# A quantile graph layer on one core: loads and first list reordered, pair folds joined into 512 columns

**Profiler page.** The page is one execution under the profiler, slowest core; times in us unless marked ns, Lnnn a source line. Parts: engine busy times, 40 slices in busy tenths (PEclk is TensorE's granted clock), DMA queues, the critical chain, the costliest instruction groups (busy, mean ns, idle before and its releaser), DMA issues.

```text
span 586.5 us, 10949 instructions
## 1 busy us (share of the span) xinstructions
PE 427.7 (73%) x3523; PEld 303.9 (52%) x3523; DVE 449.2 (77%) x1803; ACT 278.0 (47%) x842; POOL 377.1 (64%) x389
## 2 busy tenths in 40 slices
PE   3486969680064877839898767839798699987995
PEld 1273737370052554627675446536576467755674
DVE  3689998999999399999996189799999978842100
ACT  5566373734065725452527635212536826376332
POOL 5005777777777777777777787777777777740000
PEclk9997867686565877768777879687787787976978
DMA  8975975786114466672122361321412151112002
GB/s 276 272 285 147 142 240 170 193 144 208 25 22 25 23 170 203 185 196 55 25 24 22 27 203 27 60 53 33 23 26 25 21 99 24 25 20 53 20 0 40
DMA packets 56962, 56.20 MB, mean 96 GB/s; under 512 B 41284, under 2 KB 43204, under 8 KB 56900
## 3 DMA queue, kind: packets, MB, share of 16 engines
q1 hardware_dynamic: 12612, 35.77, 17.9%
q0 software_dynamic: 11008, 11.29, 17.0%
q10 hardware_dynamic: 33280, 8.39, 6.6%
HBM read 49.13 MB, written 6.29 MB: 95 GB/s over the span
## 4 chain that ended last, share of the span: by engine, by line
DVE 44%; PE 39%; ACT 8%; issue 4%; DMA 3%; SPq 2%; ACTq 0%; DVEq 0%
PE ps L1229 9%; DVE arena L768 8%; DVE arena L777 7%; PE ps L1250 5%; ACT arena L1024 5%; PE ps L1254 5%; DVE onehot L587 5%; PE ps L1169 4%; DMA adj_ring<-in_adj 3%; PE ps L1277 3%; PE ps L1269 3%; PE ps L1270 3%; PE ps L1257 2%; ACT parts L1040 2%; PE ps L1275 2%
## 5 line engine op out<-in xcount | busy, mean ns | idle before, releaser
L533 POOL DMA_INDIRECT arena<-table,nidx x344 | 369.2, 1073 | 144.4 <-issue 104.5
L1229 PE MATMUL ps<-arena,ident 128*128 128x128 f32 (+1 forms) x280 | 80.1, 460 | 59.0 <-ACT arena L1024 58.9
L768 DVE TENSOR_TENSOR arena<-arena 128x128 f32<-128x128 f32 (+1 forms) x416 | 110.4, 310 | 15.3 <-DMA arena<-table,nidx 9.7
L777 DVE TENSOR_TENSOR arena<-arena 128x128 f32<-128x128 f32 (+1 forms) x392 | 103.5, 306 | 1.2
L1229 PEld LDWEIGHTS ps<-arena,ident 128*128 128x128 f32 x280 | 60.6, 282 | 77.5 <-issue 44.5
L1024 ACT ACTIVATE arena<-arena,wgt 128x64 f32<-128x64 f32 x352 | 85.3, 336 | 30.7 <-DVE arena L777 30.7
L951 ACT ACTIVATE signs<-adj_ring,below 128x1024 f16<-128x1024 f32 x64 | 73.1, 1149 | 12.1 <-DMA adj_ring<-in_adj 11.4
L1250 PE MATMUL ps<-onehot,parts 128*128 128x256 f16 x256 | 42.0, 319 | 13.8 <-issue 9.9
L1157 PE MATMUL ps<-signs,eyes 128*128 128x256 f16 x256 | 50.9, 336 | 0.0
L1059 ACT ACTIVATE o_sb<-ps 128x256 f32<-128x256 f32 x32 | 12.3, 383 | 79.7 <-PE ps L1257 79.7
L587 DVE TENSOR_SCALAR onehot<-descend,srec 128x1024 f16<-128x1024 f16 x64 | 26.2, 479 | 29.4 <-PE ps L1257 29.4
(11 more groups left out here) (161 smaller groups left out, 621.3 us busy)
## 6 DMA issues: line engine op xcount, KB each, us to landing
adj_ring<-in_adj SPq DMA_DIRECT2D x64, 512.0 KB, 5.2
arena<-table,nidx POOLq DMA_INDIRECT x344, 2.8
table<-xh ACTq DMA_DIRECT2D x8, 256.0 KB, 2.7
h_rows<-xh ACTq DMA_DIRECT2D x8, 256.0 KB, 3.4
xr<-in_x ACTq DMA_DIRECT2D x8, 256.0 KB, 3.8
out<-yb ACTq DMA_DIRECT2D x8, 256.0 KB, 3.9
xh<-in_x SPq DMA_DIRECT2D x1, 256.0 KB, 3.0
table<-padrow SPq DMA_DIRECT2D x8, 0.2 KB
```

Source lines behind the costliest of these rows:

```text
L533: pool.indirect_dma_start(out=wires(g, k)[:, s, r * len(GROUPS[g]) + i, :], out_offset=None, in_=tables[b][:, :], in_offset=bass.IndirectO ...
L768: mins.append(note(nc.vector.tensor_tensor(G[:, mn, :, :], G[:, sa, :, :], G[:, sb_, :, :], ALU.min)))
L777: last = note(nc.vector.tensor_tensor(G[:, mx, :, :], G[:, sa, :, :], G[:, sb_, :, :], ALU.max), sorted_ready if (depth, j) == ends else None)
L1229: last = nc.tensor.matmul(bank[:, fill:fill + n, :], ident[:, :], G[:, where[r], :, :], start=first and r == 0, stop=False, skip_group_che ...
```

**Timings so far.**

| | before |
|---|---|
| median of 3 executions | 589.05 us (586.54 to 590.78) |
| profiled execution, its own time | 588.19 us |
| its span in the profile | 586.5 us |
| PE (TensorE) busy | 427.7 us, 73% |
| DVE (VectorE) busy | 449.2 us, 77% |
| ACT (ScalarE) busy | 278.0 us, 47% |
| POOL (GpSimd) busy | 377.1 us, 64% |
| DMA rate, first three slices of 14.7 us | 276, 272, 285 GB/s |
| chain that ended last | DVE 44%, PE 39%, ACT 8%, issue 4%, DMA 3% |

**Computes.**

```python
h = relu(layernorm(x))                               # x: (8, 1024, 64)
nb = (adj > 0) & ~eye;  m = nb.sum(-1)               # adj: (8, 1024, 1024), about 4 neighbours a node
skip = where(m > 10, (m + 1) // 2, 1)
removed = nb & (skip > 1) & ((rank_in_row + 1) % skip == 0)
valid = adj_with_self & ~(removed | removed.T)
agg = sum(w * quantile(h over valid, tau) for tau, w in [(.25, .25), (.5, .5), (.75, .25)])
y = relu((h + agg) @ W1 + b1) @ W2 + b2
out = x + y * mask
```

**Change tried.** On the load queue, four adjacency tiles are issued before the small weights instead of two, and `x` of graphs 1 to 7 is issued behind tile 11 instead of ahead of tile 8 and its ring mates. In the first list, three of four pairs (`EARLY`) are folded and read before the row sums are complete; `statistics(1)` goes from inside `list_rows(0)` to behind `list_sorted(0)`; the square root of `normalise(0)` goes between the fourth and the fifth sign. In every list `top_hot` is made right behind `onehot`, ahead of the remaining pairs and of `res`. A pair's two tiles are folded by five products of 512 columns instead of ten of 256, behind one wait for both signs; the key row is doubled for it.

```diff
+    EARLY = PAIRS - 1
-        key_rows = sb("key_rows", [2, NF], FP16)
+        key_rows = sb("key_rows", [2, 2, NF], FP16)
 (sync)
-            load_adj(0)
-            load_adj(1)
+            for c in range(NRING):
+                load_adj(c)
             sp.dma_start(mask8[:, :], ...
...
-            for c in range(2, NT // CH):
-                if c == T // CH:
+            for c in range(NRING, NT // CH):
+                if c == T // CH + NRING:
                     sp.wait_ge(x_in, 16)
                     sp.dma_start(xh[:, T:NT, :], x_t[:, T:NT, :]).then_inc(x_in, 16)
                 load_adj(c)
 (vector, list_rows)
+                if b == 0:
+                    for i in range(EARLY):
+                        top_entries(i)
                 dve.wait_ge(signed, (b + 1) * T)
...
-                for i in range(PAIRS // 2):
-                    top_entries(i)
+                if b >= 1:
+                    for i in range(PAIRS // 2):
+                        top_entries(i)
...
                 for t in range(T):
                     hot = make_hot(use, t, posd[:, t:t + 1])
+                dve.wait_ge(*hot)
+                for q in range(FOLD):
+                    note(nc.vector.tensor_scalar(top_hot[:, q, :, :], onehot[:, :, 0:P], ...), top_hot_ready)
+                for i in range(EARLY if b == 0 else PAIRS // 2, PAIRS):
+                    last_ent = top_entries(i)
                 dve.wait_ge(high_ready, b + 1)
...
                 note(nc.vector.scalar_tensor_tensor(res[:, :, :], ...), res_ready)
-                for i in range(PAIRS // 2, PAIRS):
-                    last_ent = top_entries(i)
-                dve.wait_ge(*hot)
-                for q in range(FOLD):
-                    note(nc.vector.tensor_scalar(top_hot[:, q, :, :], onehot[:, :, 0:P], ...), top_hot_ready)
...
-                if b + 1 < B:
+                if 0 < b < B - 1:
                     statistics(b + 1)
 (vector, list steps)
                     list_sorted(i)
+                    if i == 0:
+                        dve.wait_ge(low_ready, 1)
+                        statistics(1)
 (scalar)
-            signs_of(0, 0, T)
+            signs_of(0, 0, T // 2)
+            deviations(0)                  # the square root that normalise(0) began with
+            signs_of(0, T // 2, T)
             normalise(0)
 (tensor, fold_pair)
-                for s in range(2):
-                    t = b * T + 2 * i + s
-                    pe.wait_ge(signed, t + 1)
-                    nc.tensor.matmul(fold_ps[:, u % 2, s, :], ones_h[0:2, :], key_rows[:, :], start=True, stop=False)
-                    for q in range(FOLD):
-                        last = nc.tensor.matmul(fold_ps[:, u % 2, s, :], eyes[:, q, :],
-                                                signs[:, t % NSIGN, q * NF:(q + 1) * NF],
-                                                start=False, stop=q == FOLD - 1)
+                t = b * T + 2 * i
+                pe.wait_ge(signed, t + 2)
+                at = t % NSIGN
+                nc.tensor.matmul(fold_ps[:, u % 2, :, :], ones_h[0:2, :], key_rows[:, :, :], start=True, stop=False)
+                for q in range(FOLD):
+                    last = nc.tensor.matmul(fold_ps[:, u % 2, :, :], eyes[:, q, :],
+                                            signs[:, at:at + 2, q * NF:(q + 1) * NF],
+                                            start=False, stop=q == FOLD - 1)
                 last.then_inc(folded, 1)
 (tensor, list steps)
-                    for pair in range(ahead.get(i, 0), PAIRS // 2):
+                    before_count = EARLY if i == 0 else PAIRS // 2
+                    for pair in range(ahead.get(i, 0), before_count):
                         fold_pair(i, pair)
```

More of the change, by code:

```diff
@@ L480, in _ @@
             pool.memset(eyes[:, :, :], 0.0).then_inc(pool_step, 1)
-            pool.memset(key_rows[:, :], 0.0).then_inc(pool_step, 1)
+            pool.memset(key_rows[:, :, :], 0.0).then_inc(pool_step, 1)
             pool.memset(tri[:, :], 1.0).then_inc(pool_step, 1)
@@ L491, in _ @@
                                    channel_multiplier=1).then_inc(consts_made, 1)
-            pool.iota(key_rows[0:1, :], [[-1, NF]], base=NF, channel_multiplier=0,
+            pool.iota(key_rows[0:1, :, :], [[0, 2], [-1, NF]], base=NF, channel_multiplier=0,
                       allow_small_or_imprecise_dtypes=True).then_inc(pool_step, 1)
             pool.wait_ge(pool_step, 7)
-            pool.affine_select(out=key_rows[:, :], in_=key_rows[:, :], compare_op=ALU.is_equal,
-                               fill=float(512 * ((1 << FOLD) - 1)), base=0, pattern=[[0, NF]],
+            pool.affine_select(out=key_rows[:, :, :], in_=key_rows[:, :, :], compare_op=ALU.is_equal,
+                               fill=float(512 * ((1 << FOLD) - 1)), base=0, pattern=[[0, 2], [0, NF]],
                                channel_multiplier=1).then_inc(consts_made, 1)
@@ L604, in list_rows, with top_entries @@
                 cut = slice(b * T, (b + 1) * T)
+                def top_entries(i):
+                    u = unit_no(b, i)
+                    dve.wait_ge(folded, u + 1)
+                    note(nc.vector.max(ent[:, 2 * i, :], fold_ps[:, u % 2, 0, :]))
+                    return note(nc.vector.max(ent[:, 2 * i + 1, :], fold_ps[:, u % 2, 1, :]), fold_free)
+                if b == 0:
+                    for i in range(EARLY):
+                        top_entries(i)
                 dve.wait_ge(signed, (b + 1) * T)
@@ L635, in list_rows @@
                     hot = make_hot(use, t, posd[:, t:t + 1])
+                dve.wait_ge(*hot)
+                for q in range(FOLD):
+                    note(nc.vector.tensor_scalar(top_hot[:, q, :, :], onehot[:, :, 0:P], float(512 << q), None,
+                                                 ALU.mult), top_hot_ready)
+                for i in range(EARLY if b == 0 else PAIRS // 2, PAIRS):
+                    last_ent = top_entries(i)
                 dve.wait_ge(high_ready, b + 1)
@@ L640, in list_rows @@
                                                     ALU.mult, ALU.subtract), res_ready)
-                for i in range(PAIRS // 2, PAIRS):
-                    last_ent = top_entries(i)
-                dve.wait_ge(*hot)
-                for q in range(FOLD):
-                    note(nc.vector.tensor_scalar(top_hot[:, q, :, :], onehot[:, :, 0:P], float(512 << q), None,
-                                                 ALU.mult), top_hot_ready)
                 dve.wait_ge(*last_ent)
@@ L957, in signs_of, with deviations @@
                         sign(b * T + i)
-            def normalise(b):
+            def deviations(b):
                 cut = slice(b * T, (b + 1) * T)
@@ L962, in normalise @@
                 act.activation(var[:, cut], var[:, cut], ACT.Sqrt).then_inc(std_ready, 1)
+            def normalise(b):
+                cut = slice(b * T, (b + 1) * T)
                 act.wait_ge(shift_ready, b + 1)
@@ L1104, in _ @@
                     if i + 1 < B:
+                        deviations(i + 1)
                         normalise(i + 1)
@@ L1165, in fold_top @@
                 pe.wait_ge(top_hot_ready, FOLD * (b + 1))
-                nc.tensor.matmul(fold_ps[:, u % 2, 0, :], ones_h[0:2, :], key_rows[:, :], start=True, stop=False)
+                nc.tensor.matmul(fold_ps[:, u % 2, 0, :], ones_h[0:2, :], key_rows[:, 0, :], start=True, stop=False)
                 for t in range(T):
@@ L1298, in _ @@
                     count_degrees(i)
-                    for pair in range(PAIRS // 2, PAIRS):
+                    for pair in range(before_count, PAIRS):
                         fold_pair(i, pair)
```

**After the run.** Run time went down by 0.57%.

The changed kernel takes 583.44 us (median of 9 executions, 581.72 to 584.21); the kernel before, run on the same chip, takes 586.54 us. The ratio is 0.9943 with a 95% interval of 0.9918 to 0.9967: 3.1 us faster by the medians, 3.3 us by the ratio, a gain of 0.3 to 0.8%.

What follows compares the result with a forecast made beforehand. Loads, then VectorE, bound the first list; later VectorE is nearly always busy, with TensorE in the chain after the first sort. 2.3 + 0.9 + 0.5 + 1.3 + 1.2 = 6.2 us off 589.05; predicted 583.5 us, 578 to 589 in 8 of 10 cases.

Steps and rivals of the forecast that it cites:

- 2.3 us for VectorE in the first list: First list: with statistics of graph 1 (3.2 us) behind the list, indices come about 6 us earlier; 2.3 us gained for VectorE.
- the loads and the top fold: First list: with x behind tile 11 and tiles 2 and 3 issued earlier, the signs end about 2.4 us sooner.
- an earlier gather is worth nothing by itself: First list: the first gather comes about 6 us earlier with the indices; the sum has no term for it.
- top_hot earlier: Later lists: fold_top comes about 1.3 us forward; counted 0.9 us for lists 1 to 5, 0.5 in list 6, 1.3 in list 7.
- joint folds: Four tiles on the chain, twice in the kernel: 0.6 us saved each time, 1.2 us; folds elsewhere are hidden.

**Why the prediction was right or wrong.**

The time came out as forecast, 583.44 us for a predicted 583.5 us, but part of that is luck: the kernel before measured 586.54 us in nine executions for the 589.05 us of the first three. The forecast gain was 6.2 us; 3.1 us were measured by the medians, 3.3 us by the ratio.

**The main cause of the outcome.** The gain comes from the lists behind the first, and about half of what the change could give is lost again in the first list. Joint products (a pair of tiles folded by five products of 512 columns instead of ten of 256) in just four of the 32 pairs, those that TensorE folds between the sums of a sort step, gave 3.9 us by the ratio (0.9934). `top_hot` ahead of the last pairs in lists 1 to 7 alone gave 2.3 us (0.9961). Moving the statistics of graph 1 behind the first list cost 3.4 us: with these statistics alone put back the kernel was 6.7 us faster than before (0.9885) instead of 3.3 us (0.9943). The loads and the first list, as they were changed, added nothing that can be seen: the reordering as a whole, without joint products, gave 1.8 us (0.9970).

**The step that failed: 2.3 us for VectorE in the first list.** The prediction took the statistics' 3.2 us off the way to the indices, which were to come 6 us earlier, and put VectorE's wait for the top fold at nothing. But in the kernel before the statistics lay where VectorE would have waited for 1.8 of these 3.2 us anyway: they began at 33.73 us, the top fold ended at 35.5 us, and it was read at 36.9 us. Moved behind the list, they left a wait of 2.46 us in their old place and took 3.5 us in their new one, directly ahead of the second list. The indices came 3.0 us earlier, and the second list began at 50.05 us for 49.22 us. In other profiles of kernels with the old first list it began between 48.5 and 50.4 us, so the first list is level at best. With the statistics back it began at 48.01 us.

**Right in direction, short in size: the loads and the top fold.** The signs were to end 2.4 us sooner and ended 1.0 us sooner. The prediction read that the large load of `x` goes out ahead of the first graph's last tile; it goes out behind it. Timeline of the load queue, first of the kernel before, then of the changed one (the eighth tile's load; `x` is at 19.32 us there):

```profile
12.73 0.33 SPq L433 DMA_DIRECT2D adj_ring<-in_adj  x1
13.28 0.82 SPq L449 DMA_DIRECT2D xh<-in_x  x1
```

```profile
11.92 0.33 SPq L434 DMA_DIRECT2D adj_ring<-in_adj  x1
```

From its issue to its sign this tile took 5.8 us before and 5.6 us after, so nearly all of the 1.0 us is its earlier issue. The first gather was to come 6 us earlier and came 3.0 us earlier. Part of that shortfall is the top fold: it started 3.2 us earlier, but its 32 products took 6.11 us for 4.95 us, because more of them ran at TensorE's lower rate (0.21 us a product up to 32.4 us, 0.11 us from there on; the last section has the rows).

**Right: an earlier gather is worth nothing by itself.** The prediction counted nothing for it. Putting the statistics back delayed the first gather by 1.75 us (47.53 for 45.78 us) and made the kernel faster. In the changed kernel GpSimd gathers without another wait up to 516.7 us, but VectorE waits for gathers only three times, 8.2 us in all, and ahead of the very last sort classes.

**Right in place for list 7: top_hot earlier.** Expected were 0.9 us over lists 1 to 5, 0.5 us in list 6 and 1.3 us in list 7, 2.7 us in all; alone, the new order gave 2.3 us. List 7 took 26.7 to 28.2 us in three profiles with the new order and 28.1 to 29.3 us in six with the old one. List 6, from its row positions to the next `shift`, shows nothing (25.7 to 26.3 us for 25.3 to 26.6 us). Nor do lists 1 to 3, where VectorE waited for TensorE only 1.9 us in all in the kernel before.

**Right in place, wrong in size: joint folds.** 1.2 us were forecast for the folds on the chain and nothing for the others. Joint products in just the four pairs folded between sums gave as much (0.9934) as in all 32 (0.9934), and 160 extra products of one column elsewhere took nothing of it back (0.9931). A pair took 1.29 us for 1.51 us, so the rows explain 0.9 us for the four. With one more product in each of the four, so that a pair took 1.50 to 1.55 us again, 1.2 to 1.5 us of the gain were left. So most of it goes with the time, or the work, of these pairs, but it is about three times as large as that time.

The rest shows in the traces as equal work at another granted clock. The stretch ahead of the folds of list 6, 144 products that the change does not touch, took 28.36 us at 0.80 in the kernel before and 25.47 us at 0.89 in the changed one; but the kernel before, profiled again, had 26.79 us at 0.86. The last batches (from the end of TensorE's last sum to the end of the kernel) took 45.3 to 45.5 us in five of nine profiles and 48.2 to 48.6 us in the other four, which are both of the kernel before, the changed one and the one with joint products in list 6 only. That four shorter pairs bring the better pattern more often is argued from single profiles, not shown: the mean clock of whole executions was higher in two of three kernels with joint products (0.796 for 0.791 with four pairs, 0.799 for 0.793 with all) and not in the third. Why the gain is larger than the time of the pairs stays open.

**The parts don't add.** 3.9 us for joint products alone and 1.8 us for the reordering alone became 3.3 us together. The profile of the changed kernel has the slower last batches, 2.8 us longer than in either part's. The intervals, each about 1.4 us to a side, would also allow much of this.

**What to carry to other kernels.**

Before moving work "out of the way", look at what its engine would do in that place without it: work that fills a wait is free there, and costs its full time where it is put. Where a chain alternates between engines, shorten the few products that stand between its waits, since four pairs of 32 carried the whole gain of the joint products here. Take times of single stages from more than one profile: equal work took up to 3 us longer in one than in another here, at a lower granted clock.

**What was not expected of the hardware.**

- A product of 512 columns costs less than two of 256: in the sort steps five products of 512 columns took 1.29 us for the 1.51 us of ten of 256; the work in columns is the same.
- Up to about 32 us, TensorE worked at about half its later rate, though the rows grant it a clock of 1.00. View of the fold products in two stretches of the changed kernel (us, busy time and count of products, of weight loads, granted clock, DMA share, GB/s):

```profile
20.00:24.00 4.00, 1.89 (x4) 0.43 (x4) 1.00 0.87 237
40.00:45.00 5.00, 2.07 (x8) 0.62 (x8) 1.00 0.68 233
```

  A product took 0.47 us in the first and 0.26 us in the second; by their ratio, 1.8, these are the two levels, 1.2 and 2.4 GHz. The change of rate falls inside the top fold, whose 32 products are equal. View of these products in two stretches (products that straddle a border count in both), first of the kernel before, then of the changed one:

```profile
30.52:33.23 2.71, 2.71 (x13) 1.00 1.04 399
33.23:35.47 2.24, 2.24 (x21) 1.00 0.95 322
```

```profile
27.29:32.37 5.08, 5.08 (x25) 1.00 1.14 270
32.37:33.40 1.03, 1.03 (x10) 1.00 1.10 353
```

  The products follow each other at 0.21 us in the first stretch and 0.11 us in the second. The change comes at 33.2 us before and at 32.4 us after, so of the fold that was moved forward by 3.2 us 24 products ran at the lower rate instead of 13. The traces' first record of the granted clock stands at 33.2 and 32.3 us; the 1.00 ahead of it does not agree with the rate of the products.
- TensorE can pause for 5.14 us inside a loop of equal products with nothing to wait for that the profile shows (the reordering alone, list 3). What held it was not tested.
